# A decoder layer on one core: who copies turned tiles, where some steps stand, and how many buffers the final sum has

### What does this kernel compute?

```python
x = _layernorm(x + _L0_attn_ref(x, Wqkv, bqkv, W1w, W2w, W1r, W2r, bias_scale, Wout, bout))   # self
x = _layernorm(x + _L0_xattn_ref(x, ctx_768, w_q, w_kv, w_out, b_out))                        # cross
x = _layernorm(x + _L0_ffn_ref(x, gate_w, w_gate_up, w_down, shared_gate_up, shared_down))    # experts

# self attention, per head
logits = q @ k.T * DH ** -0.5 + abs(rd_M @ Jw.T) * bias_scale     # lines of 6 numbers, running outer sums
attn = softmax(where(causal, logits, -inf)); out = (attn @ v) @ Wout.T + bout

# experts: the top 4 of 32, gates made to sum to 1, at most 256 tokens to an expert
buf = zeros(E, C + 1, h).at[e_s, slot].set(x[t_s])
expert_out = (silu(gate) * up) @ w_down                           # gate, up = split(buf @ w_gate_up)
routed = zeros_like(x).at[t_s].add(expert_out[e_s, slot] * gate)
shared = (silu(gate) * up) @ shared_w_down
return routed + shared
```

### What was edited?

- In self attention, ScalarE now copies the turned tiles of both heads of a slot (before, VectorE copied those of the odd heads), and they all use a banks.
- The drains of TensorE behind the value projection, the first key projection and the second half of the cross values are gone; SyncE waits for the copy of their result before it refills the operand, and its loop over the sequences is written out.
- The order of some steps differs: the second half of the cross values, the sums of self attention, the second half of the keys; in the first pass the steps of the next sequence are one slot later.
- The key and value weights of cross attention have a semaphore of their own, and the first context and input rows are loaded ahead of the other weights.
- The turned input of the shared expert is kept in SBUF for seven sequences; only that of sequence 5 is turned again. The order of the last pass differs.
- GpSimd reads the row numbers of the experts' results in place (before, it copied them for each group of eight experts, behind all earlier stores).
- The final sum has sixteen gather buffers instead of eight, all gathers are issued at its start, by SyncE and ScalarE in turn, and it goes by rounds of two tiles instead of four.

```diff
-    own = {7: [("keys", 0)], 8: [("sums", 0)], 9: [("turn_out", 0)]}
+    own = {7: [("keys", 0)], 9: [("turn_out", 0)]}
     if cross_part:
         for n in range(CROSS_SLOTS):
             steps.append(("cross", n))
             if n == 0:
-                steps.append(("queries", 2))
+                steps += [("queries", 2), ("vals", 1), ("take_vals", 0)]
 ...
             steps.append(("attend", n))
-            if n == 1:
-                steps += [("vals", 1), ("take_vals", 0)]
     if not self_part:
-        steps += [("xs", 0), ("xs", 1)] + [("out2", q) for q in range(4)]
-        steps += [("norm2", 0), ("up", 0), ("norm2", 1), ("x2t", 0), ("gate", 0), ("choose", 0), ("up", 1), ("xs", 2),
-                  ("choose", 1), ("place", 0), ("place", 1), ("hidden", 0), ("hidden", 1)]
-        for b in range(2, B):
-            steps += [("up", b), ("down", b - 2)] + [("xs", b + 1)] * (b + 1 < B - 1) + [("hidden", b)]
+        steps += [("xs", TURNED_LATE)] + [("out2", q) for q in range(4)]
+        steps += [("norm2", 0), ("up", 0), ("up", 1), ("hidden", 0), ("norm2", 1), ("x2t", 0), ("down", 0), ("gate", 0),
+                  ("choose", 0), ("up", 2), ("hidden", 1), ("choose", 1), ("up", 3), ("hidden", 2), ("place", 0),
+                  ("place", 1), ("down", 1), ("hidden", 3)]
+        for b in range(4, B):
+            steps += [("up", b), ("down", b - 2), ("hidden", b)]
         return steps + [("down", B - 2), ("down", B - 1), ("place", 2)]
     steps += [("turn_heads", w) for w in range(4)]
     for n in range(SELF_SLOTS):
         steps.append(("self", n))
+        if n == PAIRS:
+            steps.append(("sums", 0))
         if cross_part:
             steps += beside_self.get(n, [])
         steps += [k for k in own.get(n, []) if cross_part or k[0] != "keys"]
         if not cross_part:
             steps += {2: [("keys", 0)], 4: [("keys", 1)]}.get(n, [])
         if next_part:
-            steps += beside_next.get(n, [])
-    tail = [("vproj", 0), ("outputs", 0), ("choose", 1), ("take_v", 0), ("out", 0), ("vals", 0), ("keys", 1), ("norm1", 0), ("place", 0),
+            steps += beside_next.get(n if cross_part or n > 4 else n - 1, [])
+    tail = [("vproj", 0), ("outputs", 0), ("choose", 1), ("take_v", 0), ("out", 0), ("vals", 0), ("norm1", 0), ("place", 0), ("keys", 1),
 ...
-                a.append(("pt", 2 * n - 2))
-                d.append(("pt", 2 * n - 1))
+                a += [("pt", 2 * n - 2), ("pt", 2 * n - 1)]
 ...
-        xst = [x1t] + [mr[:, :, :, :].rearrange("p a n c -> p (a n c)")[:, 0:2 * T].rearrange("p (k t) -> p k t", k=2)]
+        x2_keep = sb("x2_keep", [P, 3, 2, T])
+        halves = [zero[:, h * 2 * T:(h + 1) * 2 * T] for h in range(2)]
+        halves.append(mr[:, :, :, :].rearrange("p a n c -> p (a n c)")[:, 0:2 * T])
+        halves = [w.rearrange("p (k t) -> p k t", k=2) for w in halves]
+        x2ts = halves[0:2] + [x2_keep[:, n, :, :] for n in range(3)] + [x1t, halves[2], x2t]
 ...
-        NC = 4
-        ROUNDS, COMBINE_STEPS = N // P // NC, 2 * K + 2 * NC
-
-
-        DT = 2 * ROUNDS
+        NC = 2
+        ROUNDS, COMBINE_STEPS = N // P // NC, K + 2 * NC
 ...
         gr = [w.rearrange("p (s c n) -> p s c n", c=K, n=D)[:, s, :, :] for w, n in (
-            (prpt[:, :], NC), (abnl[:, 0:NC // 2 * K * D], NC // 2),
-            (wall_s[:, :, :].rearrange("p k n -> p (k n)"), NC // 2)) for s in range(n)]
-        acc, yo = (w[:, :, :].rearrange("p j (s n) -> p j s n", s=NC) for w in (v2, o2))
+            (prpt[:, :], 4), (abnl[:, :], 3), (wall_s[:, :, :].rearrange("p k n -> p (k n)"), 2),
+            (wkv_s[:, :, :].rearrange("p k n -> p (k n)"), 3), (stage[:, :, :, :, :].rearrange("p w j g n -> p (w j g n)"), 4))
+            for s in range(n)]
 ...
+        def load_rows_of(engine, tiles):
+
+
+            for s in range(4):
+                engine.wait_ge(ye_stored[s], 32 * E // 4)
+            for t in tiles:
+                engine.dma_start(gr[t], by_token[SLOTS + t * P * K:SLOTS + (t + 1) * P * K, :].rearrange(
+                    "(p k) n -> p k n", k=K)).then_inc(gathered[t], 16)
 ...
+        def x2t_of(b, late=False):
+
+
+            return x2t if b == TURNED_LATE and not late else x2ts[b]
 ...
                                 wkv[:, (2 * g + f) * 256:(2 * g + f + 1) * 256].rearrange("(k p) n -> p k n", p=XD)
-                                 ).then_inc(loaded2, 16)
+                                 ).then_inc(kv_loaded, 16)
                 sp.dma_start(wkv_s[half, :, 512:1024],
                              wkv[:, XH * XD + f * 512:XH * XD + (f + 1) * 512].rearrange("(k p) n -> p k n", p=XD)
-                             ).then_inc(loaded2, 16)
+                             ).then_inc(kv_loaded, 16)
+            for f in range(2):
+                sp.dma_start(ct[f * XD:(f + 1) * XD, :, :], ctxT[0, :, :].rearrange("(k p) t -> p k t", p=XD)
+                             ).then_inc(ctx_loaded, 16)
+            sp.dma_start(xr[:, :, :], x[0, :, :].rearrange("(j p) n -> p j n", p=P)).then_inc(xr_loaded, 16)
 ...
+            def copied(u, *n):
+
+                sp.wait_ge(d_done, u.d + (u.dn[n] + 1 + RD))
+
+            copied(in_turn[0], "g1", TT - 1)
 ...
-                    if u.s is not None:
-                        pe.drain().then_inc(xt_used, 1)
 ...
-                    o = d_free("pt", h) if h % 2 else a_free("pt", h)
+                    o = a_free("pt", h)
                     for c in range(3):
                         mm = pe.transpose(o[:, c * P:(c + 1) * P], pr[:, h % RING, c * P:(c + 1) * P], ident)
-                    mm.then_inc(d_ready if h % 2 else a_ready, 1)
+                    mm.then_inc(a_ready, 1)
 ...
-                    vec_took(*(("xs", b) if b < B - 1 else ("x2t",)))
-                    src = xst[b % 2] if b < B - 1 else x2t
+                    if b == TURNED_LATE:
+                        vec_took("xs", b)
+                    elif b == B - 1:
+                        vec_took("x2t")
+                    src = x2t_of(b, True)
 ...
-                            pe.wait_ge(loaded2, 16 * 12)
-                            pe.wait_ge(prepared2, 1)
+                            pe.wait_ge(kv_loaded, 16 * 6)
 ...
-                            h = 2 * n - 2
-                            nc.scalar.copy(pt[:, h % RING, 0:384], ready("pt", h)[:, 0:384]).then_inc(a_done, 1)
+                            for h in (2 * n - 2, 2 * n - 1):
+                                nc.scalar.copy(pt[:, h % RING, 0:384], ready("pt", h)[:, 0:384]).then_inc(a_done, 1)
 ...
-                    elif name == "choose" and n:
+                    elif name == "place" and n == 2:
 ...
-            def load_rows_of(t):
-                r, s = t // NC - 2, t % NC
-                if r >= 0 and s < 2:
-                    act.wait_ge(fin_step, COMBINE_STEPS * r + 2 * (K - 1) + s + 1)
-                elif r >= 0:
-                    act.wait_ge(summed, 2 * r + s - 1)
-                act.dma_start(gr[t % (2 * NC)], by_token[SLOTS + t * P * K:SLOTS + (t + 1) * P * K, :].rearrange(
-                    "(p k) n -> p k n", k=K)).then_inc(gathered[t % (2 * NC)], 16)
-
-            def apply3(r):
+            load_rows_of(act, range(1, N // P, 2))
+            for r in range(ROUNDS):
             ...
-                e0, i64 = NE * i, 32 * NE // 4 * i
-                if not first:
-                    for s in range(4):
-                        pool.wait_ge(ye_stored[s], i64)
-                pool.tensor_tensor(turn_p[:, 6:7], powers[:, 0:1], powers[:, 0:1], ALU.mult)
-                pool.tensor_copy(own_now[:, :], own_i[:, i * 2 * NE:(i + 1) * 2 * NE]).then_inc(own_step, 1)
-                pool.wait_ge(own_step, i + 1)
+                e0 = NE * i
                 for s in range(NE):
                     pool.wait_ge(ye_done, e0 + (s + 3))
-                    pool.tensor_tensor(turn_p[:, 7 + s:8 + s], powers[:, 0:1], powers[:, 0:1], ALU.mult)
+                    pool.tensor_tensor(turn_p[:, 7 + e0 + s:8 + e0 + s], powers[:, 0:1], powers[:, 0:1], ALU.mult)
                     for c in range(2):
                         pool.indirect_dma_start(
                             out=by_token[:, :],
-                            out_offset=bass.IndirectOffsetOnAxis(ap=own_now[:, 2 * s + c:2 * s + c + 1], axis=0),
+                            out_offset=bass.IndirectOffsetOnAxis(ap=own_i[:, 2 * (e0 + s) + c:2 * (e0 + s) + c + 1], axis=0),
```

More of the change, by code:

```diff
@@ L57 @@
 PAIRS, GROUPS = XH // 2, XH // 4
+TURNED_LATE = 5
 CROSS_SLOTS, SELF_SLOTS = PAIRS + 2, PAIRS + 2
@@ L326, in build @@
         own_s = ones[0:NS, :]
-        own_i, own_now = (hp[:, :, :].rearrange("p k e -> p (k e)")[:, w].bitcast(U32)
-                          for w in (slice(0, NS), slice(NS, NS + 2 * 8)))
+        own_i = hp[:, :, :].rearrange("p k e -> p (k e)")[:, 0:NS].bitcast(U32)
         NE = 8
@@ L350, in pe_tile @@
         def pe_tile(n):
-            return n // 2 * NC + 2 + n % 2
```

(103 more changed lines are left out.)

28 lines of the change are left out of this document (10 added, 18 removed).

### What does the profiler show before the change?

One profiled execution on the slowest core, in us unless ns is written; L12 is line 12 of the kernel. 1 busy time (PEld: TensorE's weight loads), 2 busy tenths in 40 slices (PEclk: granted clock), 3 DMA queues, 4 the chain that ended last, 5 costly groups with the idle time before them and its releaser, 6 DMA issues.

```text
span 1014.1 us, 18683 instructions
## 1 busy us (share of the span) xinstructions
PE 900.8 (89%) x6527; PEld 654.9 (65%) x6527; DVE 647.6 (64%) x2099; ACT 460.8 (45%) x1508; POOL 297.7 (29%) x297
## 2 busy tenths in 40 slices
PE   6878998999899989999999999999989978989945
PEld 4656675666567666766676667666755666778834
DVE  6555877587767766776776687758553744434426
ACT  2563564367345734672566256535642510223303
POOL 1040004421350316040504240433004206277731
PEclk9799999999999999999999999999879999999979
DMA  9970000200020001000100110010001034479666
GB/s 268 403 290 21 17 2 1 69 11 2 12 68 1 2 22 58 2 2 22 58 2 2 37 43 2 2 44 25 1 2 41 1 125 125 152 256 295 202 227 238
DMA packets 51657, 79.93 MB, mean 79 GB/s; under 512 B 7712, under 2 KB 40288, under 8 KB 51568
## 3 DMA queue, kind: packets, MB, share of 16 engines
q1 hardware_dynamic: 41072, 53.55, 16.3%
q0 software_dynamic: 8192, 16.82, 4.6%
q10 hardware_dynamic: 2304, 8.39, 2.2%
HBM read 43.05 MB, written 35.72 MB: 78 GB/s over the span
## 4 chain that ended last, share of the span: by engine, by line
PE 69%; DVE 13%; issue 6%; POOL 4%; ACT 3%; DMA 3%; ACTq 0%; POOLq 0%; DVEq 0%; SPq 0%
PE bank L726 7%; PE bank L712 6%; PE bank L770 5%; PE bank L611 5%; PE bank L678 5%; PE bank L781 5%; PE bank L689 4%; PE bank L741 4%; PE bank L557 3%; PE bank L629 3%; PE bank L923 3%; PE bank L592 3%; DVE abnl L1367 2%; POOL by_token L1186 2%; PE bank L644 2%
## 5 line engine op out<-in xcount | busy, mean ns | idle before, releaser
L998 ACT ACTIVATE prpt<-bank,nm 128x256 f32<-128x256 f32 x256 | 117.9, 472 | 105.8 <-DVE nm L1422 105.8
L989 ACT ACTIVATE prpt<-abnl,nm 128x128 f32<-128x128 f32 (+1 forms) x256 | 113.4, 444 | 17.5 <-DVE nm L1367 17.5
L1422 DVE TENSOR_REDUCE nm<-bank 128x2 f32<-128x512 f32 x128 | 82.2, 683 | 56.8 <-PE bank L726 56.8
L1145 POOL TENSOR_TENSOR rv<-va,powers 128x2 f32<-128x2 f32 x8 | 5.7, 717 | 318.2 <-DVE va L1398 318.2
L1367 DVE CUSTOM_DVE_ANT_0 abnl<-abnl,bank,nsgn 128x128 f32<-128x128 f32 (+1 forms) x256 | 91.4, 410 | 0.6 <-issue 0.3
L1133 POOL TENSOR_TENSOR rn<-ss,powers 128x64 f32<-128x64 f32 x7 | 73.8, 10544 | 34.5 <-DVE ss L1324 34.5
L1018 ACT ACTIVATE abnl<-bank 128x384 f32<-128x384 f32 x128 | 55.8, 488 | 57.5 <-PE bank L615 56.6
L1580 DVE COPY prpt<-bank 128x512 f32<-128x512 f32 x128 | 81.7, 679 | 0.0
L726 PE MATMUL bank<-kt,abnl 64*128 64x256 f32 x512 | 72.6, 401 | 2.2 <-issue 1.9
L741 PE MATMUL bank<-cst,prpt 128*128 128x128 f32 x512 | 71.7, 280 | 1.0
L741 PEld LDWEIGHTS bank<-cst,prpt 128*128 128x128 f32 x512 | 54.7, 141 | 24.5 <-ACT prpt L998 16.5
(11 more groups left out here) (217 smaller groups left out, 1846.8 us busy)
## 6 DMA issues: line engine op xcount, KB each, us to landing
slots<-zero SPq DMA_DIRECT2D x16, 512.0 KB, 14.4
by_token<-zero SPq DMA_DIRECT2D x16, 512.0 KB, 14.3
prpt<-wgu SPq DMA_DIRECT2D x32, 256.0 KB, 3.2
stage<-wdn SPq DMA_DIRECT2D x32, 128.0 KB, 3.6
abnl<-slots SPq DMA_DIRECT2D x16, 256.0 KB, 4.0
wall_s<-slots SPq DMA_DIRECT2D x16, 256.0 KB, 4.6
prpt<-by_token ACTq DMA_DIRECT2D x8, 512.0 KB, 6.1
ct<-ctxT SPq DMA_DIRECT2D x16, 192.0 KB
```

The costliest lines, as they stand in the source:

```text
L989: ins = nc.scalar.activation(pr[:, h % RING, cols], nl[:, h % RING, cols], ACT.Exp, bias=nm[:, h % RING, j:j + 1], scale=-1.0, accum_out=r ...
L998: ins = nc.scalar.activation(pr[:, h % RING, j * T:(j + 1) * T], o[:, j * T:(j + 1) * T], ACT.Exp, bias=nm2[:, h % RING, j:j + 1], scale=1 ...
```

### How long did it take before?

| what | before |
|---|---|
| median of 3 runs (lowest to highest) | 1016.84 us (1015.87 to 1017.1) |
| the profiled execution's own time | 1015.9 us |
| its span | 1014.1 us |
| TensorE (PE) busy | 900.8 us, 89% |
| VectorE (DVE) busy | 647.6 us, 64% |
| ScalarE (ACT) busy | 460.8 us, 45% |
| GpSimd (POOL) busy | 297.7 us, 29% |
| 300 to 400 us: PE, DVE, ACT busy | 93.66, 73.16, 53.56 us |
| 820 to 860 us: PE busy | 30.64 us |
| 976 to 1009 us: PE, DVE, ACT busy | 19.34, 20.79, 7.53 us |

### What did the forecast say?

TensorE, 89% busy, was taken as the bound, so only its idle time could be won, and more at the two ends. Gains of 9 + 7 + 2 + 4 + 2 = 24 us gave 993 us, between 981 and 1007.

### Faster or slower?

The kernel now needs 2.8% less time.

The changed kernel takes 987.16 us (median of 4 runs, 986.79 to 991.21) against 1016.36 us before (4 runs, one more than in the table of before, 1014.72 to 1017.1): ratio 0.9724, 95% interval 0.9696 to 0.9752, or 29.2 us less. The profiled execution took 987.04 us with a span of 985.1 us.

A forecast was written before the change was run, and what follows sets the result against it.

The forecast's parts named there:

- 9 us over eight passes: Attention passes: turned copies moved to ScalarE, earlier projection of the second half of cross values, smaller waits and drains win 9 us.
- at most 8.3 us of waits: Before L689, the projection of the second half of the cross values: projecting earlier takes away at most 8.3 us.
- smaller waits: In the eight passes: part of TensorE's smaller waits also goes, counted within the 9 us without its own figure.
- The rival, ScalarE as the pace of self attention: 64 more copies of 0.49 us make ScalarE the pace: 31 us more against 15 won, about 1033 us; slower: 0.06.
- about 7 us: Last pass: six of seven repeated turns and their waits fall away until the slots' scatter becomes the limit; about 7 us won.
- about 2 us sooner: Expert stage: GpSimd no longer waits at each group of eight for all stores; the last store comes about 2 us sooner.
- I count 4 us: Final sum: sixteen buffers remove the refills' waits, VectorE stays the limit and each add depends on the previous; 4 us won.
- 2 us at the start: Start of the kernel: keys waiting for their own weights alone give 2 us.

### Why the prediction's direction held, and where its sum was off

Forecast were 993 us (981 to 1007); measured were 987.16 us. The main cause of the outcome is the move of the odd heads' turned copies in self attention from VectorE, and its PSUM banks, to ScalarE and its banks: with that move alone undone the changed kernel took 1003.08 us, so 15.9 of the 29.2 us hang on it while the rest stands. Alone in the kernel before it gave 7.1 us (1007.81 against 1014.93 us); up to the end of the last self part it was 12.5 us ahead there, and an unchanged final sum that took 4.0 us longer lost part of this.

The sum had 24 us of gain, the times gave 29.2. That they lie so near is partly luck: by the stretches of the two traces, the passes and the last pass gave 17 us more than was counted, and the start, the expert stage and the final sum together 12 us less.

- **"9 us over eight passes": mis-sized by more than half.** The stretch from the first self part to the last pass became 21.6 us shorter (4.8 in the first pass, 11.1 in the six mid passes, 5.7 in the end pass). The step that failed was to count, for the copies, only the 4.7 us that TensorE waited for the copies themselves. The turned tiles also took their turn of the three banks that VectorE empties, so that a later product got a bank whose scores VectorE had only just begun to work on. TensorE waited for such logits 7.5 us before the next sequence's projection, 6.3 us before the scores and 3.8 us before the experts' input is turned; in the changed kernel only 3.3 us before the scores are left. With the copies put back, these waits and those for the copies sum to 22.2 us again. VectorE was not behind with its work: in each of the 24 waits for logits before the change it had stood idle for 0.4 us or more since its last copy of 0.55 us.
- **"at most 8.3 us of waits" before the early values' projection: they moved.** The cross part of a mid pass was 40.92 us before and 41.09 us after. TensorE passes the projection without waiting and then waits 1.2 us for ScalarE's exponentials before the next scores, 8.6 us in seven passes. With the projection at its old place the cross part took 41.3 us, so its order is worth 0.2 us a pass.
- **The order of small steps in self attention wasn't counted, beyond "smaller waits".** With the sums one slot later and the keys earlier again the kernel took 998.77 us, and a mid self part 55.02 us instead of 54.1: about 5.5 of the 11.1 us in six passes, most of it a wait of 0.9 us for the sums' reciprocals.
- **The rival, ScalarE as the pace of self attention, did not come about.** In a mid self part ScalarE was busy 33.19 of 54.10 us; the copies fill time in which it waited for VectorE's logits before (17.5 us in all before the exponentials of self attention, 4.1 us after).
- **"about 7 us" in the last pass: right in mechanism, 11.4 us in size.** The first expert now waits for the scatter (7.5 us of TensorE idle), as forecast. What was missed is that the scatter itself starts earlier: 13.07 us after the last norm's first step, against 16.11. With the turns of the shared expert put back in the new order that became 17.75 us, and the kernel took 993.0 us. The stretch to the first expert was then 4.8 us longer, which is what the kept turns are worth; the other 6.6 us come with the rest of that pass's changes, which were not separated.
- **"about 2 us sooner" in the expert stage: not seen.** From the first expert to the last store it took 111.23 us, against 110.07. The group's wait is gone, and the last store comes 3.2 instead of 4.1 us after the last result's copy ends; but TensorE starts the stage, after its idle time, at the low clock (a granted 0.57 over the first 4.8 us, 1.00 before), where the first eight turns and the first eight products of the experts took 1.94 and 3.08 us against 1.06 and 1.99 before.
- **The final sum, "I count 4 us": wrong in sign, 2.9 us longer.** The refill wait that sixteen buffers remove was TensorE's (2.7 us), while VectorE set the pace, so they gave little; and the dependence of each add on the one just before it, which the prediction named but didn't price, cost more. The loss lies in the last twelve tiles, 18.9 us against 16.1. With rounds of four tiles and the same sixteen buffers such a round took 5.04 us, where two rounds of two take 6.32 us, and the final sum got back 2.1 of the 2.9 us.
- **"2 us at the start" for the keys' own wait: the wait went, the time can't be seen.** TensorE waited 2.0 us before the first keys before, and not at all after. But the first self part began at 25.6 us in both, and with only the copies moved, and 1.9 us of this wait still there, that part took 56.77 us, against 57.06 us in the changed kernel. The granted clock there was 0.91 and 0.88, so the runs don't settle what the wait was worth.

What stays open is the end pass, whose self part fell from 60.21 to 54.33 us. It stayed at 54.9 us with the copies put back and at 54.3 us with the old order, and was still 58.96 us when the copies alone were moved in the kernel before. The granted clock is the visible difference (0.79 to 0.81 before, 0.89 to 0.94 after): TensorE's busy time there, for the same work, fell from 52.7 to 48.1 us, which is 4.6 of the 5.9 us. Which part of the change brought it wasn't found; the drains, the loads' waits, the keys' own wait and the in-place row numbers were not tried alone.

### What carries over to other kernels?

A wait for a buffer names the instruction that emptied it, not the reason why that buffer's turn had come. When results move from one ring of buffers to another, work out again which buffer each later result gets, and count the waits that this moves, not only those on the moved results. A wait that goes by reordering should be looked for again a few instructions later before it is counted as gain. Before buying buffers for a stage, check that the engine that sets its pace is the one that waits for them, and keep two independent chains in flight on it.

### What did the runs show of the hardware?

- On VectorE, a 128x256 multiply-add with 0.48 us of its own time can start 0.40 us after an independent one, but 0.52 us after one whose result it waits for. In the Trainium skill, the page "VectorE: DVE Perf Modes", section "The DRAIN you can't avoid", says that eight copies with a semaphore after each took as long as eight with one after the last. No run here makes that comparison, since each add waits for a semaphore in both forms; waiting for the add just before, and not for the last but one, made 0.12 us each.
- TensorE's clock was at its low level behind 7.5 us of idle time: the first eight expert products took 3.08 us there, and 1.99 us at a granted 1.00 in the kernel before, where the expert stage began after a pause of 1.7 us. In the end pass the granted clock fell to 0.50 (1.2 of 2.4 GHz) at three places in the kernel before (from about 716, 740 and 757 us) and at two in the changed one (from about 702 and 725 us), while the mid self parts stayed at 1.00 (in one of them TensorE was busy 51.53 of 56.12 us).
